# A static order of operations re-planned with other durations and finer priorities

**Trace summary.** The page is one execution under the profiler, slowest core; times in us unless marked ns, Lnnn a source line. Parts: engine busy times, 40 slices in busy tenths (PEclk is TensorE's granted clock), DMA queues, the critical chain, the costliest instruction groups (busy, mean ns, idle before and its releaser), DMA issues.

```text
span 768.3 us, 13051 instructions
## 1 busy us (share of the span) xinstructions
PE 733.4 (95%) x4471; PEld 540.7 (70%) x4471; DVE 517.1 (67%) x1138; ACT 397.0 (52%) x698; POOL 464.0 (60%) x677
## 2 busy tenths in 40 slices
PE   8999899999999988999999999999989999999995
PEld 6888555555545667877767877786877777688874
DVE  6986567877767588677758765988976666820114
ACT  5321278888888664434235455434455644543411
POOL 4635323553344434947477867958896885894733
PEclk9999689999999999999999999999999999999998
DMA  9004737655480022765762444535354231252301
GB/s 332 16 1 109 262 97 247 193 186 179 164 283 11 1 106 75 234 214 169 254 192 83 141 142 127 164 111 158 82 156 121 76 90 43 78 150 73 100 1 55
DMA packets 56994, 101.39 MB, mean 132 GB/s; under 512 B 13728, under 2 KB 17312, under 8 KB 55008
## 3 DMA queue, kind: packets, MB, share of 16 engines
q1 hardware_dynamic: 53392, 81.88, 35.2%
q0 software_dynamic: 3072, 18.09, 6.6%
q10 hardware_dynamic: 464, 0.59, 0.3%
HBM read 74.58 MB, written 27.00 MB: 132 GB/s over the span
## 4 chain that ended last, share of the span: by engine, by line
PE 71%; DVE 11%; POOL 7%; ACT 4%; issue 4%; DMA 3%; SPq 1%; DVEq 0%; ACTq 0%; POOLq 0%
PE psum L1707 22%; PE psum L1727 13%; PE psum L1548 7%; PE psum L1827 5%; PE psum L1814 5%; PE psum L1604 4%; PE psum L1518 2%; POOL wgu_lo L879 2%; PE psum L1608 2%; PE psum L1758 1%; POOL h_lo L884 1%; PE psum L1806 1%; DVE bnst L1283 1%; PE psum L1750 1%; PE psum L1524 1%
## 5 line engine op out<-in xcount | busy, mean ns | idle before, releaser
L1707 PE MATMUL psum<-xt_hi,wgu_hi 128*128 128x512 f32 (+1 forms) x352 | 140.9, 400 | 0.0
L1707 PE MATMUL psum<-xt_hi,wgu_lo 128*128 128x512 f32 (+1 forms) x352 | 139.2, 395 | 0.0
L1707 PE MATMUL psum<-xt_lo,wgu_hi 128*128 128x512 f32 (+1 forms) x352 | 138.4, 393 | 0.0
L879 POOL TENSOR_TENSOR wgu_lo<-raw,wgu_hi 128x512 fp32r<-128x512 f32 (+1 forms) x88 | 118.0, 1345 | 26.7 <-ACT wgu_hi L1059 26.0
L1473 DVE TENSOR_REDUCE negmax<-psum 128x2 f32<-128x512 f32 (+3 forms) x128 | 99.4, 821 | 42.1 <-PE psum L1608 41.8
L929 POOL TENSOR_SCALAR_AFFINE_SELECT probs<-probs 128x256 f32<-128x256 f32 x128 | 52.1, 408 | 101.8 <-ACT probs L1119 100.3
L1119 ACT ACTIVATE probs<-psum 128x1024 f32<-128x1024 f32 (+3 forms) x128 | 87.6, 703 | 25.0 <-PE psum L1814 22.7
L1344 DVE TENSOR_TENSOR hf<-sg,psum 128x512 f32<-128x512 f32 (+1 forms) x44 | 30.0, 683 | 90.9 <-PE psum L1707 59.7
L1059 ACT ACTIVATE wgu_hi<-raw 128x512 fp32r<-128x512 f32 (+1 forms) x88 | 54.4, 618 | 64.6 <-PE psum L1707 33.7
L879 POOL TENSOR_TENSOR wd_lo<-raw,wd_hi 128x512 fp32r<-128x512 f32 (+1 forms) x44 | 59.4, 1358 | 38.9 <-ACT wd_hi L1066 38.9
L1707 PEld LDWEIGHTS psum<-xt_hi,wgu_lo 128*128 128x128 f32 (+1 forms) x352 | 65.4, 186 | 15.6 <-issue 0.6
(11 more groups left out here) (223 smaller groups left out, 1553.8 us busy)
## 6 DMA issues: line engine op xcount, KB each, us to landing
raw<-full SPq DMA_DIRECT2D x60, 256.0 KB, 2.7
raw<-in_gu_t SPq DMA_DIRECT2D x40, 256.0 KB, 2.9
stage_w<-in_w SPq DMA_DIRECT2D x30, 256.0 KB, 2.9
full<-stage_w SPq DMA_DIRECT2D x30, 256.0 KB, 3.1
xt_hi<-turned POOLq DMA_DIRECT2D x7, 1024.0 KB, 5.1
xt_lo<-turned POOLq DMA_DIRECT2D x7, 1024.0 KB, 7.4
turned<-w_hi SPq DMA_DIRECT2D x52, 128.0 KB, 3.3
turned<-w_lo SPq DMA_DIRECT2D x26, 128.0 KB, 2.4
```

What stands on the lines that cost most here:

```text
L879: nc.gpsimd.tensor_tensor(lo, src, hi.bitcast(F32), ALU.subtract).then_inc(sem("w_lo"), 1)
L1707: ins = nc.tensor.matmul(bank[q % 3][0:n, :], (wgu_hi, wgu_lo)[hi_w][:, q % 4, k, 0:n], XT[hi_x][:, k, ch * 512:ch * 512 + 512], start=ite ...
```

**Timings so far.**

| what | value |
|---|---|
| time, median of three runs | 769.91 us (766.72 to 771.07) |
| the profiled execution's own time | 770.04 us |
| its span | 768.3 us |
| PE busy | 733.4 us (95% of the span) |
| DVE busy | 517.1 us (67%) |
| POOL busy | 464.0 us (60%) |
| ACT busy | 397.0 us (52%) |
| chain that ended last, PE's share | 71% |

**Task.**

```python
x = x + ln(attention(ln(x)))      # 32 heads of 16, rotary, causal softmax, wq wk wv wo
x = x + ln(lora_ffn(ln(x)))       # silu(gate) * up -> down, hidden 1376, rank-16 additions
x = x + ln(mixer(ln(x)))          # 512 -> 64, 4 layers of (long conv, 64-256-64 MLP), 64 -> 512
x = x + ln(quant_ffn(ln(x)))      # silu(a) * b -> down, hidden 1376, 4-bit weights times scales
```

**Modification.** No operation, buffer, semaphore or dependency is added or dropped. Three inputs of the scheduler differ: the default lag between an event and its users (0.15 to 0.07), some thirty of the planned durations (nearly all PE ones go down, most of the changed DVE ones go up), and the table of priorities, which has an entry for each kind of operation and part (block and chunk) in place of 19 groups. The numbers of the table now reach from -2832 to 2965, against -189 to 387.

```diff
-        def put(engine, us, *event, after=(), rank=1, lag=0.15):
+        def put(engine, us, *event, after=(), rank=1, lag=0.07):
...
-            put("DVE", 1.0, "y_stats", s, tau, after=(ready,), rank=rank)
+            put("DVE", 1.1, "y_stats", s, tau, after=(ready,), rank=rank)
...
-                put("PE", 0.7, "xt", s, tau, after=(("xn", s, tau), *xt_bank_free(s, tau)), rank=0)
+                put("PE", 0.45, "xt", s, tau, after=(("xn", s, tau), *xt_bank_free(s, tau)), rank=0)
...
-            put("DVE", 1.25, "h_stats", ch, n, k, after=(source,), rank=0)
+            put("DVE", 1.45, "h_stats", ch, n, k, after=(source,), rank=0)
...
-                    main(0.235 * len(parts_of(s, part)), "gate_up", s, ch, m, g, part, after=start + [("lora_x", ch)] * (s == 1 and part == 2))
+                    main(0.2285 * len(parts_of(s, part)), "gate_up", s, ch, m, g, part, after=start + [("lora_x", ch)] * (s == 1 and part == 2))
...
-                main(0.71, "down", s, ch, gq, j, m, after=start + [("h_lo", s, ch, m), ("w_lo", s, ch, m, 2)])
+                main(0.69, "down", s, ch, gq, j, m, after=start + [("h_lo", s, ch, m), ("w_lo", s, ch, m, 2)])
...
-                put("DVE", 2.2, "turns", l, k, after=(("side_lo", 2), ("wo", THEN_WO[-1]), ("turns", l, k - 1), ("full", 1, 0, 3 + l)), rank=3)
+                put("DVE", 3.1, "turns", l, k, after=(("side_lo", 2), ("wo", THEN_WO[-1]), ("turns", l, k - 1), ("full", 1, 0, 3 + l)), rank=3)
...
-        put("DVE", 3.2, "scales", after=(("side_lo", 2), ("full", 1, 0, 8)), rank=3)
+        put("DVE", 1.1, "scales", after=(("side_lo", 2), ("full", 1, 0, 8)), rank=3)
...
-        URGENT = {('boundary', 0, 0): 9, ('boundary', 1, 0): 387, ('boundary', 1, 1): -19, ('boundary', 2, 0): 48, ('boundary', 2, 1): 43, ('boundary', 3, 0): -31,
...
+        URGENT = {('active', 0): 1495, ('active', 1): 1159, ('affine', 0): 1528, ('affine', 1): 1378, ('bout_hi',): 301, ('bout_lo',): -44,
+                  ('carry',): -4, ('cos_in', 0): 897, ('cos_in', 1): 1238, ('cos_out', 0): 1115, ('cos_out', 1): 1409,
...
         def part_of(what, *i):
-            if what in ("q_in", "q_shift", "q_scale", "q_keep"):
-                return "dequant", 0, 0
...
+            if what in ("w_in", "w_hi", "w_lo", "gate_up", "silu", "full", "h_hi", "h_lo", "down"):
+                return what, i[0], i[1]
...
+            return (what,)
```

More of the change, by code:

```diff
@@ L362, in boundary @@
                 put("POOL", 0.8, "y_off", tau, after=(("y_rstd", s, tau), ("offsets", ch)), rank=0)
-            put("DVE", 0.78, "x_sum", s, tau, after=(("y_rstd", s, tau),) if s < 3 else (("y_scale", tau), ("y_off", tau)), rank=rank)
+            put("DVE", 0.95 if s < 2 else 0.75, "x_sum", s, tau, after=(("y_rstd", s, tau),) if s < 3 else (("y_scale", tau), ("y_off", tau)), rank=rank)
             if s < 3:
@@ L367, in boundary @@
                 put("ACT", 0.82, "xn", s, tau, after=(("x_rstd", s, tau), xn_free(s, tau), *([("wo", FIRST_WO[-1])] if s == 0 else [])))
-                put("PE", 0.7, "xt", s, tau, after=(("xn", s, tau), *xt_bank_free(s, tau)), rank=0)
+                put("PE", 0.45, "xt", s, tau, after=(("xn", s, tau), *xt_bank_free(s, tau)), rank=0)
                 if s == 1:
                     put("ACT", 0.65, "xt_mix", s, tau, after=(("xt", s, tau), ("win", tau - 2)), rank=0)
-                    put("PE", 1.05, "win", tau, after=(("xt_mix", s, tau), ("merge", NM - 1), ("lora_x", 1), *([("h_zero", ch, 0)] if tau % TB == 2 else [])), rank=0)
+                    put("PE", 0.5, "win", tau, after=(("xt_mix", s, tau), ("merge", NM - 1), ("lora_x", 1), *([("h_zero", ch, 0)] if tau % TB == 2 else [])), rank=0)
                 else:
@@ L379, in norm @@
             source = (("h_zero", ch, k) if n == 0 else ("h_conv", ch, n - 1, k) if n % 2 else ("h_mlp", ch, n - 1, k))
-            put("DVE", 1.25, "h_stats", ch, n, k, after=(source,), rank=0)
+            put("DVE", 1.45, "h_stats", ch, n, k, after=(source,), rank=0)
             put("POOL", 1.15, "h_rstd", ch, n, k, after=(("h_stats", ch, n, k),), rank=0)
             put("ACT", 0.65, "h_norm", ch, n, k, after=(("h_rstd", ch, n, k),), rank=0)
-            put("PE", 0.3, "h_turn", ch, n, k, after=(("h_norm", ch, n, k),), rank=0)
+            put("PE", 0.2, "h_turn", ch, n, k, after=(("h_norm", ch, n, k),), rank=0)
         def mixer(ch):
@@ L392, in mixer @@
                     put("ACT", 0.47, "active", ch, n, k, after=(("h_turn", ch, n, k),), rank=0)
-                    put("DVE", 0.4, "cos_in", ch, n, k, after=(("active", ch, n, k), ("turns", l, 1)), rank=0)
+                    put("DVE", 0.52, "cos_in", ch, n, k, after=(("active", ch, n, k), ("turns", l, 1)), rank=0)
                     put("POOL", 0.6, "sin_in", ch, n, k, after=(("active", ch, n, k), ("turns", l, 1)), rank=0)
@@ L398, in mixer @@
                     put("POOL", 0.6, "cos_out", ch, n, k, after=(("cos_scan", ch, n, k),), rank=0)
-                    put("DVE", 0.45, "sin_out", ch, n, k, after=(("sin_scan", ch, n, k),), rank=0)
-                    put("PE", 0.65, "h_back", ch, n, k, after=(("cos_out", ch, n, k), ("sin_out", ch, n, k), ("scales",)), rank=0)
+                    put("DVE", 0.5, "sin_out", ch, n, k, after=(("sin_scan", ch, n, k),), rank=0)
+                    put("PE", 0.45, "h_back", ch, n, k, after=(("cos_out", ch, n, k), ("sin_out", ch, n, k), ("scales",)), rank=0)
                     put("DVE", 0.28, "h_conv", ch, n, k, after=(("h_back", ch, n, k),), rank=0)
@@ L407, in mixer @@
                     put("DVE", 0.3, "affine", ch, n + 1, k, after=(("h_turn", ch, n + 1, k),), rank=0)
-                    put("PE", 0.7, "up", ch, n + 1, k, after=(("affine", ch, n + 1, k), *up_bank_free(ch, n + 1, k)), rank=0)
+                    put("PE", 0.6, "up", ch, n + 1, k, after=(("affine", ch, n + 1, k), *up_bank_free(ch, n + 1, k)), rank=0)
                     for f in range(2):
                         put("ACT", 0.45, "gate", ch, n + 1, k, f, after=(("up", ch, n + 1, k), *([("gate", ch, n + 1, k, 0)] * f)), rank=0, lag=0.15 * f)
-                    put("PE", 1.0, "h_down", ch, n + 1, k, after=(("gate", ch, n + 1, k, 1),), rank=0)
+                    put("PE", 0.88, "h_down", ch, n + 1, k, after=(("gate", ch, n + 1, k, 1),), rank=0)
                     put("DVE", 0.28, "h_mlp", ch, n + 1, k, after=(("h_down", ch, n + 1, k), ("h_bias", ch, n + 1, k)), rank=0)
@@ L417, in mixer @@
             for tau in range(TB * ch, TB * ch + TB):
-                put("PE", 1.35, "wout", tau, after=(("bout_lo",), ("affine", ch, n, tau % TB // 2), *wout_bank_free(tau)), rank=0)
+                put("PE", 0.75, "wout", tau, after=(("bout_lo",), ("affine", ch, n, tau % TB // 2), *wout_bank_free(tau)), rank=0)
                 boundary(2, tau, ("wout", tau))
@@ L444, in weights @@
                 if c == 2 and s == 1 and ch == 0:
-                    put("PE", 0.4, "merged", m, after=(("side_lo", 2), ("merge", m - 1), ("lora_x", 0)), rank=0)
+                    put("PE", 0.26, "merged", m, after=(("side_lo", 2), ("merge", m - 1), ("lora_x", 0)), rank=0)
                     put("DVE", 0.75, "merge", m, after=(("merged", m), ready))
@@ L494, in wo_product @@
             tau = THEN_WO[n]
-            main(2.9, "wo", tau, after=[("o_lo", tau)] + ([("y_wo", THEN_WO[n - 2])] if n >= 2 else []))
+            main(2.78, "wo", tau, after=[("o_lo", tau)] + ([("y_wo", THEN_WO[n - 2])] if n >= 2 else []))
             put("ACT", 0.65, "y_wo", tau, after=(("wo", tau),), rank=0)
         def lora_tokens(ch):
-            main(2.9, "lora_xa", ch, after=(("side_lo", 0), ("side_lo", 1), *turned_tiles(0, ch), ("merge", NM - 1 if ch else -1)))
+            main(2.78, "lora_xa", ch, after=(("side_lo", 0), ("side_lo", 1), *turned_tiles(0, ch), ("merge", NM - 1 if ch else -1)))
             put("ACT", 0.65, "lora_xh", ch, after=(("lora_xa", ch),) + ((("gate_up", 1, 0, NM - 1, 1, 2),) if ch else ()), rank=0)
@@ L525, in sandwich @@
         for n, tau in enumerate(THEN_WO):
-            main(0.65, "o_turn", tau, after=(("o_lo", THEN_WO[n - 2] if n >= 2 else FIRST_WO[-1]), ("wo", FIRST_WO[-1])))
+            main(0.5, "o_turn", tau, after=(("o_lo", THEN_WO[n - 2] if n >= 2 else FIRST_WO[-1]), ("wo", FIRST_WO[-1])))
             put("ACT", 0.65, "o_hi", tau, after=[("o_turn", tau)] + ([("wo", THEN_WO[n - 2])] if n >= 2 else []), rank=0)
@@ L537, in sandwich @@
         lora_tokens(0)
-        put("ACT", 2.8, "decay", after=(("full", 1, 0, 1),), rank=3)
+        put("ACT", 1.5, "decay", after=(("full", 1, 0, 1),), rank=3)
         for l in range(DEPTH):
             for k in range(2):
-                put("DVE", 2.2, "turns", l, k, after=(("side_lo", 2), ("wo", THEN_WO[-1]), ("turns", l, k - 1), ("full", 1, 0, 3 + l)), rank=3)
+                put("DVE", 3.1, "turns", l, k, after=(("side_lo", 2), ("wo", THEN_WO[-1]), ("turns", l, k - 1), ("full", 1, 0, 3 + l)), rank=3)
         for q, (m, c) in enumerate(QUANT):
```

(58 more changed lines are left out.)

**Forecast.** PE was taken to bound the kernel behind the attention, with at most near 18 us to save; about 7 us recovered from 770 gave about 763 us, range 754 to 771 us.

**After the run.** The kernel now needs 1.4% more time.

The changed kernel takes 778.74 us (median of 4 runs, 777.10 to 779.53) against 768.32 us before (4 runs, 762.29 to 771.07): a ratio of 1.0144 with a 95% interval of 1.0077 to 1.0210. It is slower by about 10 us (1.4%).

The account below looks back on a forecast made before the run.

Parts of the forecast that it names:

- Behind the attention PE bounds the kernel: From 250 to 600 us PE idles 16.1 us in all; its 333.9 us of work stay; the upper bound is near 18 us.
- somewhat under half of 18 us: Behind the attention, better durations and separate priorities were to shorten PE's many short waits, recovering about 7 us.
- The longest named wait: Behind the attention, PE waits for the hidden tile's low half from POOL: 2.7 us in two waits.
- The half-clock stretch at the start of FFN 1: For 5 us there, behind idle time, PE was granted 0.66 of its clock, costing some 1.7 us.
- The last 18 us: At the end PE idles 8.4 of 18.3 us in the last tile's dependent chain; up to 1 us may come.
- The strongest way to the other side: Mixer steps overtake weight splits; PE waits 8 us more, its clock drop costs 1.7 us; about 780 us; slower: chance 0.15.

**Why the prediction was wrong.**

It forecast 763 us, a gain of 7 us; the kernel got 10 us slower. It reasoned so:

- *Behind the attention PE bounds the kernel, and an order can only change PE's idle time and what follows from it, the clock.* Right as a frame. PE's work behind the attention is the same; its idle time rose from 16.8 to 24.0 us and its busy time, through half-clock stretches, from 472.2 to 480.4 us.
- *PE's waits arise where the plan was wrong about durations; better durations and finer priorities take them away, somewhat under half of 18 us.* This step failed: the new durations are no better guide to an order. Both orders can be placed in the plan by one set of durations. By the new set the new order leaves PE 27.1 us idle and the old order 49.9; by the old set it is 23.7 against 11.1, and the chip showed 24.0 against 16.8. The finer table doesn't make up for it, and neither half of the change does better by itself: with the new table and the old durations the kernel took 794.5 us, with the new durations and the old table 791.0 us.
- *The longest named wait is that for the low half of the hidden tile, 2.7 us.* The idle time was summed from 250 us on, but the waits were listed from 300 us. From 250 us on PE's longest wait was the one for the normed input between blocks, 4.0 us in all, and this one grew most, to 7.5 us. The busy share of POOL was also read too high for the first two stretches (33% and 67%, not 70 to 80%), but no term rests on it.
- *The half-clock stretch at the start of FFN 1 follows idle time and might be saved.* The mechanism was right, and it worked the other way. This stretch itself grew from 3.4 to 6.8 us. And in the two stretches where a mixer runs beside an FFN, PE was granted half its clock at three bunches of waits, for 10.2, 6.8 and 6.8 us, where the kernel before kept full clock.
- *The last 18 us are a chain that depends on itself and give little.* Right: from PE's last product to the end of the span 8.2 us before, 8.5 us after.
- *The strongest way to the other side: mixer steps overtake weight splits, PE waits 8 us more and drops its clock once more, 780 us.* The time was near, in part by luck, and the cause the opposite: it was the FFN that ran ahead of the mixer. PE waited 7.1 us more, but the clock dropped three times more in the overlapped stretches and PE was busy 8.3 us longer, not 1.7. That makes 15.4 us behind the attention; the times differ by 10.4.

The main cause, outright: in the two stretches where a mixer, a long chain of small steps over all engines, hides behind the products of an FFN, the new order spends those products too early. The mixer of chunk 0 reaches its last norm 7.6 us later than before, with 57 FFN matmuls left to cover its end where there were 88. Its last output products, norms and turns then stand alone on PE, with 6.85 us of waits inside 12 us, and the products behind them run at half clock. The two stretches lose 7.9 and 7.6 us, half of it idle time and half slower PE. With the order of the kernel before put back from just ahead of these stretches on, and the rest of the change kept, both are as long as before (131.3 and 127.6 us) and the kernel takes 761.3 us against 778.7 (767.5 for the kernel before, timed beside it). With the waits filled by matmuls that nobody reads, the waits end when they did but the clock stays up, and about 5 us come back.

The new order is the better one by the new durations only. What stays open is why they misjudge it. In the plan it is those of PE: with the new set but PE's old durations the old order has less idle time than the new one again (18.8 against 21.4 us), and with the old set but PE's new durations it has more (42.6 against 30.9). The sum of PE's planned durations fell from 495.8 to 456.5 us, where PE was busy for 472.2 us on the chip, so in sum the old ones were too long and the new ones are too short; that this is what misleads isn't shown. That the plan lets PE's results be used too soon (in 0.07 us or none) isn't enough by itself: with 0.7 us in the new set the old order is still behind (64.2 against 56.3). The plan also has one duration per step, where the scale step on DVE took 0.69 us in the median and up to 1.81 in the trace of the changed kernel, and it has no clock. Neither was tried, and no kernel was timed with an order planned by such a mixed set.

**What to carry to other kernels.**

When a static order is planned, compare orders by one set of durations, by the bottleneck engine's idle time and by where it stands; lengths and idle times of plans with different durations can't be set against each other. Before a new set of durations is trusted, place orders by it that have been timed: the new set here put the order of the kernel before 22.8 us behind the new one, and the chip had it ahead. Filler work beside a long dependent chain was worth most at the chain's end here; how much of it is left there can be counted before any run. Priorities tuned for one set of durations are not a property of the kernel: either half of the change alone was slower than both.

**What the runs showed of the hardware.**

A few microseconds of idle time that stood close together cost PE more than themselves here. Amid 6.85 us of waits between 521.5 and 533.4 us PE's clock fell to half (1.2 in place of 2.4 GHz) at 527.5 us and stayed there until 537.7 us; at the end of 2.8 us of waits between 555.3 and 558.7 us it was at half from 558.2 to 565.0 us, and after 3.5 us between 660.3 and 666.4 us from 667.4 to 674.2 us. These are the lines of the changed kernel at half clock, the first of them ahead of FFN 1:

```profile
285.10:291.90 6.80, 5.69 (x15) 4.46 (x16) 3.40 (x8) 1.18 (x3) 2.67 (x7) 0.50 0.06 20
527.40:537.70 10.30, 5.75 (x16) 4.07 (x15) 7.63 (x16) 2.74 (x4) 5.29 (x14) 0.50 0.36 112
558.20:565.00 6.80, 6.29 (x26) 5.93 (x27) 1.88 (x10) 2.60 (x6) 4.66 (x5) 0.50 0.60 178
667.40:674.20 6.80, 6.09 (x19) 4.49 (x18) 4.50 (x10) 2.65 (x4) 4.14 (x14) 0.50 0.00 0
```

At half clock the products of 512 columns began 0.43 us apart, at full clock 0.23 us. The Trainium skill, page "TensorE: Matmul & The Clock Gate", section "Wait — 56ns, not 53.3ns?", gives 426.7 ns at half and 215.7 ns at full clock from start to start of back-to-back matmuls of 512 columns. This trace agrees on the first and is a little slower on the second.

The same instructions of the attention ran at half clock for 20.5 us in one execution and not at all in another. Over 13 runs of the kernel before in one series the time went from 763.45 us at a mean clock of 0.993 to 773.43 us at 0.977. A change of 1% can hide in that, and here it half did: the loss of 15.4 us behind the attention showed as 7.9 us between the two profiled executions.
